# Mixture-of-experts segments put in two fixed phases, and 40 of 64 pick transfers without addition

**Profiler page.** How to read it: one execution, slowest core, us unless ns; L and a number is a source line. 1 busy time by engine, 2 the same in 40 slices (tenths; PEclk the granted TensorE clock), 3 DMA queues, 4 the chain that set the end, 5 groups by cost and what they waited for, 6 DMA issues and landing times.

```text
span 544.4 us, 8708 instructions
## 1 busy us (share of the span) xinstructions
PE 365.7 (67%) x1732; PEld 242.7 (45%) x1735; DVE 371.3 (68%) x968; ACT 281.2 (52%) x668; POOL 273.3 (50%) x203
## 2 busy tenths in 40 slices
PE   6565576776666355768613899999999999990000
PEld 3222232322222123346612688888877777770000
DVE  3887799999999879998589677777744444440000
ACT  3859556665553169642256576766755555550000
POOL 5320685655665025310002776666250476888885
PEclk9868699998999757569555799999999999996555
DMA  8998995000000010000840689888776889996555
GB/s 241 315 326 318 384 388 206 1 1 1 0 1 0 1 39 0 2 1 0 258 130 24 193 276 285 247 271 273 215 190 187 208 191 229 226 222 123 69 80 123
DMA packets 69027, 85.02 MB, mean 156 GB/s; under 512 B 7578, under 2 KB 50290, under 8 KB 68978
## 3 DMA queue, kind: packets, MB, share of 16 engines
q1 hardware_dynamic: 56370, 65.57, 36.7%
q0 software_dynamic: 12608, 18.91, 17.9%
HBM read 48.67 MB, written 35.78 MB: 155 GB/s over the span
## 4 chain that ended last, share of the span: by engine, by line
PE 40%; DVE 29%; issue 11%; POOL 5%; ACT 4%; DMA 4%; POOLq 3%; SPq 2%; DVEq 0%; ACTq 0%
PE ps L1295 13%; PE ps L1314 9%; DVE big L523 7%; DVE big L535 5%; POOL xt L406 5%; PE ps L1124 3%; PE ps L1305 3%; PE ps L1283 3%; POOLq L401 2%; PE ps L1106 2%; DMA g<-in_L_ffn_w_dram 2%; DMA wgate<-in_L_ffn_w_gate_dram 2%; DVE big L446 2%; PE ps L1231 1%; PE ps L1081 1%
## 5 line engine op out<-in xcount | busy, mean ns | idle before, releaser
L406 POOL DMA_INDIRECT xt<-y_dram,g x64 | 98.6, 1541 | 56.7 <-SPq L300 40.1
L1295 PE MATMUL ps<-w,area 128*128 x508 | 107.8, 335 | 1.0 <-ACT area L1015 0.4
L368 POOL TENSOR_TENSOR big<-w,big 128x1024 f32<-128x1024 f32 x32 | 75.2, 2352 | 63.4 <-ACT w L905 40.3
L394 POOL DMA_INDIRECT area<-y_dram,g x64 | 60.7, 949 | 67.5 <-DVE g L770 40.3
L810 DVE SCALAR_TENSOR_TENSOR area<-ps,area 128x96 f32<-128x96 f32 x127 | 40.3, 318 | 76.3 <-ACT area L1021 73.2
L1295 PEld LDWEIGHTS ps<-w,area 128*128 128x128 f32 x508 | 81.9, 191 | 14.0 <-issue 12.3
L523 DVE TENSOR_TENSOR_SCAN big<-ps,big 128x1024 f32<-128x1024 f32 x32 | 72.9, 2279 | 2.8 <-ACT ps L897 2.8
L1124 PE MATMUL ps<-big,ident 128*128 128x512 f32 x128 | 63.2, 617 | 1.3 <-DVE big L535 1.3
L1314 PE MATMUL ps<-g,area 96*128 96x256 f32 x202 | 63.5, 396 | 0.4 <-DMA g<-in_L_ffn_w_dram 0.3
L1015 ACT COPY area<-big 128x257 f32 x127 | 52.0, 409 | 15.7 <-issue 10.6
L1021 ACT ACTIVATE area<-ps 128x96 f32<-128x96 f32 x127 | 31.5, 248 | 27.5 <-PE ps L1295 27.1
(11 more groups left out here) (259 smaller groups left out, 624.5 us busy)
## 6 DMA issues: line engine op xcount, KB each, us to landing
y_dram<-w SPq DMA_DIRECT2D x2, 8192.0 KB, 34.7
y_dram<-area SPq DMA_DIRECT2D x64, 256.0 KB, 3.5
w<-in_L_ffn_w_dram SPq DMA_DIRECT2D x16, 768.0 KB, 9.6
g<-in_L_ffn_w_dram SPq DMA_DIRECT2D x101, 96.0 KB
ctxT<-in_L_ffn_w_dram SPq DMA_DIRECT2D x26, 96.0 KB
area<-in_L_ffn_w_dram SPq DMA_DIRECT2D x2, 1024.0 KB, 10.5
xt<-in_x_dram SPq DMA_DIRECT2D x1, 1024.0 KB, 5.8
y_dram<-area SPq DMA_DIRECT2D x1, 1024.0 KB, 5.5
```

Source lines behind the costliest of these rows:

```text
L368: pool.tensor_tensor(pair(lb[2 + m % 2]), bsb[m % 2].unsqueeze(1).broadcast_to([P, NH, 512]), du[:, :, 512 * c:512 * c + 512], ALU.mult).t ...
L394: pool.indirect_dma_start(g_buf[j % GATHERS], None, rows, bass.IndirectOffsetOnAxis(ap=idx[:, j:j + 1], axis=0)).then_inc(gathered[j % GAT ...
L406: pool.indirect_dma_start(xt[:, t, :], None, y_dram, bass.IndirectOffsetOnAxis(ap=slot[:, n:n + 1], axis=0), compute_op=ALU.add).then_inc( ...
L1295: ins = pe.matmul(ps[:, 2 + i % 2, 0:I2], gs_buf[i % 3][:, k * P:(k + 1) * P], w13[:, bass.ds(e * (KH * I2) + k * I2, I2)], start=k == 0, ...
```

**Timings so far.**

| | us |
|---|---|
| time, median of 3 runs | 549.58 |
| lowest and highest run | 548.19, 551.7 |
| the profiled execution, its own time | 546.21 |
| its span in the profile | 544.4 |

**Reference program.**

```python
router_logits = x @ w_gate                       # (1024, 64)
probs = softmax(router_logits)
topk_w, topk_idx = top_k(probs, 8)               # weights of the 8 sum to 1
topk_w = topk_w / sum(topk_w)
combine[token, topk_idx] = topk_w
h = einsum('th,ehd->etd', x, w13)                # 256 -> 2 * 96 for each expert
act = silu(h[..., :96]) * h[..., 96:]
y = einsum('eti,eih->eth', act, w2)              # 96 -> 256
x_out = x_in + einsum('eth,te->th', y, combine)  # x here is layernorm(x_in)
```

**Modification.** The segments are put in a fixed order in two phases. Segment i below 64 is tile i with the expert to whom the tile's first row belongs; TensorE reads the turned tile where it is stored, and ScalarE no longer copies it. Segment 64 + e - 1 is expert e (1 to 63) with the tile in which it begins; here w13 and w2 have fixed addresses and only the tile's offset is in a register, so the copy stays. The numbers of the segments need fewer steps on VectorE, the slots need other ones. Results are all copied by ScalarE in the first phase, and all by VectorE in the second. Of each token's 8 picks the first three add in the transfer as before. The last five (40 of the 64 transfers) go as plain transfers to a part of w13 that no segment needs any more, and VectorE adds them to the output tile; the output is stored after the last of these additions. The diff, cut to its core:

```diff
+    ADDED = 3
+    WB = KH * I2
...
-        token0 = t8[0][:, 0:1]
-        neg_ids = t8[11]
+        tile_first, tile_last, limit, shift, tile_base = (rest[:, i, :] for i in range(2, 7))
+        numbers = small[:, 176:240]
+        neg_ids, tile_at = t8[11], t8[12][:, 0:1]
...
+        picks = w13[:, 0:(K - ADDED) * NT * DM].rearrange("p (k t d) -> p k t d", k=K - ADDED, t=NT)
 
         def y_sem(i):
 
-            return (s["m_y_even"], i // 2 + 1) if i % 2 == 0 else (s["m_y_odd"], i // 2 + 1)
+            return (s["m_y_a"], i + 1) if i < TK else (s["m_y_b"], i - TK + 1)
...
             def load_w2(i):
-                sp.load(expert_of[i % 2], te_row[0:1, i:i + 1])
-                e = sp.snap(expert_of[i % 2], min_val=0, max_val=E - 1)
-                sp.dma_start(w2_buf[i % W2_RING][0:I, :], a["L1_ffn_w2"].rearrange("e p d -> (e p) d")[bass.ds(e * I, I), :]).then_inc(w2_in[i % W2_RING], 16)
+                if i < TK:
+                    sp.load(expert_of[i % 2], te_row[0:1, i:i + 1])
+                    at_ = sp.snap(expert_of[i % 2], min_val=0, max_val=(E - 1) * WB)
+                    w2_rows = a["L1_ffn_w2"].rearrange("e p d -> (e p d)")[bass.ds(at_ * (I * H // WB), I * H)].rearrange("(p d) -> p d", p=I)
+                else:
+                    w2_rows = a["L1_ffn_w2"][i - TK + 1]
+                sp.dma_start(w2_buf[i % W2_RING][0:I, :], w2_rows).then_inc(w2_in[i % W2_RING], 16)
...
-                sp.wait_ge(picked[t], 16 * K)
+                sp.wait_ge(s["out_tile"], t + 1)
                 sp.dma_start(out.rearrange("b (h p) d -> p (b h) d", p=P)[:, t, :], xt[:, t, :]).then_inc(s["stored_out"], 16)
...
+            st.add(pool.iota(tile_at, [[0, 1]], base=0, channel_multiplier=P, allow_small_or_imprecise_dtypes=True))
+            st.add(pool.iota(numbers, [[P, E]], base=TK * P - P, channel_multiplier=0, allow_small_or_imprecise_dtypes=True))
...
                     if k >= 1:
                         pool.wait_ge(picked[t], 16 * k)
-                    pool.indirect_dma_start(xt[:, t, :], None, y_dram, bass.IndirectOffsetOnAxis(ap=slot[:, n:n + 1], axis=0), compute_op=ALU.add
-                                            ).then_inc(picked[t], 16)
+                    where = bass.IndirectOffsetOnAxis(ap=slot[:, n:n + 1], axis=0)
+                    if k < ADDED:
+                        pool.indirect_dma_start(xt[:, t, :], None, y_dram, where, compute_op=ALU.add).then_inc(picked[t], 16)
+                    else:
+                        r = (k - ADDED) * NT + t
+                        pool.wait_ge(s["m_h"], TK + ((r + 1) * DM - 1) // WB)
+                        pool.indirect_dma_start(picks[:, k - ADDED, t, :], None, y_dram, where).then_inc(picked[t], 16)
...
-            st.add(v.tensor_scalar(tile_first, base, 1.0 / P, -FLOOR, ALU.mult, ALU.add))
-            st.link(v.tensor_scalar(tile_last, tend, 1.0 / P, -FLOOR - 1.0 / P, ALU.mult, ALU.add))
-            st.add(v.tensor_scalar(tile_first, tile_first, ROUND, -ROUND, ALU.add, ALU.add))
-            st.add(v.tensor_scalar(tile_last, tile_last, ROUND, -ROUND, ALU.add, ALU.add))
-            st.link(v.tensor_tensor(has, base, tend, ALU.is_lt))
-            st.link(v.scalar_tensor_tensor(out=nseg, in0=tile_last, scalar=1.0, in1=tile_first, op0=ALU.add, op1=ALU.subtract))
-            st.link(v.tensor_tensor(nseg, nseg, has, ALU.mult))
-            st.link(v.tensor_tensor_scan(segend, ones[:, 0:E], nseg, 0.0, ALU.mult, ALU.add))
-            st.link(v.tensor_tensor(seg_off, segend, nseg, ALU.subtract))
-            st.link(v.tensor_tensor(seg_off, seg_off, tile_first, ALU.subtract))
-            st.add(v.memset(doff[:, E - 1:E], 0.0))
-            st.add(v.tensor_tensor(doff[:, 0:E - 1], seg_off[:, 1:E], seg_off[:, 0:E - 1], ALU.subtract))
-            st.link(v.scalar_tensor_tensor(out=has, in0=segend, scalar=token0, in1=ones[:, 0:E], op0=ALU.is_le, op1=ALU.mult, accum_out=t8[4][:, 0:1]))
-            st.link(v.scalar_tensor_tensor(out=nseg, in0=segend, scalar=token0, in1=doff, op0=ALU.is_le, op1=ALU.mult, accum_out=t8[5][:, 0:1]))
-            st.link(v.scalar_tensor_tensor(out=t8[5][:, 1:2], in0=t8[5][:, 0:1], scalar=-1.0, in1=token0, op0=ALU.mult, op1=ALU.add))
-            st.add(v.tensor_scalar(t8[6][:, 0:1], t8[4][:, 0:1], float(E - 1), None, ALU.min))
-            st.add(v.tensor_scalar(t8[6][:, 1:2], t8[5][:, 1:2], float(TK - 1), float(GT), ALU.min, ALU.mult))
-            st.wait()
-            v.sem_inc(s["segs"], 1)
+            st.link(v.scalar_tensor_tensor(out=tile_last, in0=tend, scalar=tile_at, in1=ones[:, 0:E], op0=ALU.is_le, op1=ALU.mult, accum_out=t8[4][:, 0:1]))
+            v.tensor_scalar(t8[6][:, 0:1], t8[4][:, 0:1], float(E - 1), float(WB), ALU.min, ALU.mult).then_inc(s["segs"], 1)
+            st.link(v.tensor_scalar(tile_first, base, 1.0 / P, -FLOOR, ALU.mult, ALU.add))
+            st.link(v.tensor_scalar(tile_first, tile_first, ROUND, -ROUND, ALU.add, ALU.add))
+            v.tensor_scalar(tau_row, tile_first[0:1, :], float(TK - 1), float(GT), ALU.min, ALU.mult).then_inc(s["seg_rows"], 1)
 
             v.wait_ge(s["idx_ps"], 1)
             v.tensor_copy(idx, ps[:, 6, 0:TK]).then_inc(s["idx"], 1)
             v.wait_ge(s["seg_ps"], 1)
-            v.tensor_copy(te_row, ps[0:1, 7, 0:P]).then_inc(s["seg_rows"], 1)
-            v.tensor_copy(tau_row, ps[0:1, 7, P:2 * P]).then_inc(s["seg_rows"], 1)
-
-            st.link(v.tensor_scalar(seg_off, seg_off, float(P), None, ALU.mult))
-            st.link(v.tensor_tensor(probs, mask, seg_off.unsqueeze(1).broadcast_to([P, NT, E]), ALU.mult))
+            v.tensor_copy(te_row[0:1, 0:TK], ps[0:1, 7, 0:TK]).then_inc(s["seg_rows"], 1)
+
+            st.link(v.tensor_scalar(tile_base, tile_first, float(P), None, ALU.mult))
+            st.link(v.tensor_tensor(tile_last, tile_base, base, ALU.is_lt))
+            st.link(v.scalar_tensor_tensor(out=limit, in0=tile_base, scalar=float(P), in1=tile_last, op0=ALU.add, op1=ALU.mult))
+            st.link(v.tensor_tensor(shift, numbers, tile_base, ALU.subtract))
+
+            def each(row):
+                return row.unsqueeze(1).broadcast_to([P, NT, E])
+
+            st.link(v.tensor_tensor(probs, key, each(limit), ALU.is_le))
+            st.link(v.tensor_tensor(probs, probs, each(shift), ALU.mult))
+            st.link(v.tensor_tensor(probs, probs, mask, ALU.mult))
             st.link(v.tensor_tensor(key, key, probs, ALU.add))
             sorted_places()
...
             def gate_up(i):
                 v.wait_ge(s["m_silu"], i + 1)
+                if i < TK:
+                    v.wait_ge(s["m_w"], i + 1)
                 if i >= 2:
                     v.wait_ge(s["m_aT"], i - 1)
-                v.scalar_tensor_tensor(out=act_buf[i % 2], in0=ps[:, 2 + i % 2, I:I2], scalar=gs_buf[i % 3][:, DM:DM + 1], in1=silu_buf[i % 2],
+                v.scalar_tensor_tensor(out=act_buf[i % 2], in0=ps[:, 2 + i % 2, I:I2], scalar=gT_all[:, i, DM:DM + 1] if i < TK else gs_buf[i % 3][:, DM:DM + 1], in1=silu_buf[i % 2],
                                        op0=ALU.mult, op1=ALU.mult).then_inc(s["m_act"], 1)
...
             def take_y(i):
-                if i % 2 == 0:
+                if i >= TK:
                     q = i // 2
                     v.wait_ge(s["m_y_ps"], i + 1)
                     if q >= PAIRS:
                         v.wait_ge(s["landed"], q - PAIRS + 1)
-                    v.tensor_copy(y_buf[q % PAIRS][:, 0:DM], ps[:, 6, 0:H]).then_inc(s["m_y_even"], 1)
+                    v.tensor_copy(y_buf[q % PAIRS][:, (i % 2) * DM:(i % 2 + 1) * DM], ps[:, 6 + i % 2, 0:H]).then_inc(s["m_y_b"], 1)
...
+            for k in range(K - ADDED):
+                together = 4 if k < K - ADDED - 1 else 1
+                for t0 in range(0, NT, together):
+                    tiles_ = slice(t0, t0 + together)
+                    for t in range(t0, t0 + together):
+                        v.wait_ge(picked[t], 16 * (ADDED + k + 1))
+                    ins = v.tensor_tensor(xt[:, tiles_, :], xt[:, tiles_, :], picks[:, k, tiles_, :], ALU.add)
+                    if k < K - ADDED - 1:
+                        st.link(ins)
+                    else:
+                        ins.then_inc(s["out_tile"], 1)
...
             def copy_g(i):
-                act.load(tile_regs[i % 2], tau_row[0:1, i:i + 1])
-                at_ = act.snap(tile_regs[i % 2], min_val=0, max_val=(TK - 1) * GT)
-                act.wait_ge(s["m_gT"], min(i + 1, TK))
-                act.wait_ge(s["m_w"], min(i + 1, TK))
-                if i >= 3:
+                if i >= TK:
+                    act.load(tile_regs[i % 2], tau_row[0:1, i - TK + 1:i - TK + 2])
+                    at_ = act.snap(tile_regs[i % 2], min_val=0, max_val=(TK - 1) * GT)
+                    act.wait_ge(s["m_gT"], TK)
+                    act.wait_ge(s["m_w"], TK)
                     act.wait_ge(s["m_act"], i - 2)
```

(52 more changed lines are left out.)

**Effect.** Change in run time: -0.61%.

The changed kernel takes 546.1 us (median of 16 runs, 542.3 to 547.84) against 549.07 us of the kernel before (16 runs, 546.46 to 551.7): a ratio of 0.9939, 95% interval 0.9919 to 0.996. That is 3 us less, where 29.5 were forecast. The profiled executions stand the other way round (spans of 545.4 us after and 544.4 before) because that of before, at 546.21 us, was 2.9 us quicker than its median, and that of after, at 547.53, was 1.4 us slower than its own.

A forecast was written before the change was run, and what follows sets the result against it. GpSimd's issue of the picks was taken to bound the end, before and after the change. From 549.6 us, 24 for plain picks and 6 for segments came off and 0.5 for the last addition went on: 520 us, range 508 to 534.

The forecast's parts named there:

- GpSimd's issue of picks sets the end: Kernel's end: picks 25 to 64 start 1.84 us apart without a gap, the last at 537.42, after TensorE's end near 490.
- a plain pick takes 1.25 us from start to start, 24 us less for 40: Last 40 picks on GpSimd: 0.95 us, as the token gather, plus 0.30 of issue; 50 us in place of 74.
- results land in time: Condition for the 24 us: TensorE's end, landing and eight last-round picks come to about 505 us, ahead of GpSimd's 515.
- an order that lands the early rounds later: Way to a slower kernel: early rounds some 8 us later, plain picks still 1.54 us; 557 us, slower by over 1% 0.03.
- segments get 0.05 to 0.1 us shorter, 6 us in all: Both phases: no ScalarE copy, less VectorE work in the first, fixed weight addresses in the second; picks some 6 us earlier.
- VectorE's additions hide but for the last: End of the kernel: VectorE's additions run behind the picks; only the last adds time, under half a microsecond.

**Why the prediction was wrong.**

The prediction was 520 us, 508 to 534: 24 us less from 40 plain picks, 6 us less from shorter segments, 0.5 us more for the last addition. The kernel took 546.1 us.

**Main cause.** The new order of the segments releases the first picks 53 us later (443.43 us in place of 390.66), and GpSimd issues its picks in program order, so all 64 stand behind the first. Before the change the first 24 picks had some 30 us of waits among themselves, which the late start swallows, so pick 25, the first plain one, is 22.8 us late (487.78 against 465.01 us): as much as the 40 plain picks save in the profiled executions (21.9 us). With the two phases alone the kernel took 567.25 us against 549.33; with the plain picks alone 532.72; with both 546.1, and 523.83 when nothing but the order in which the picks are issued was changed in it. The gain of the plain picks was real and was spent on the late start.

**Why the first picks are late.** Within an expert the rows stand in the order of the tokens. The second phase takes the rows from an expert's beginning to the end of that tile, that is the rows of low token numbers. Of the rows of tokens 0 to 127, 81% fall into the second phase, of those of the last 128 tokens 14% (worked out from the routing of the inputs). So the first pick of tile 0 reads up to segment 88 of 127, where it had read up to 49. That agrees with the traces. Results are stored in pairs of segments, and the pick starts 10.4 us after the activation of the later one of its pair: segment 89's starts at 433.08 us after the change, the pick at 443.43. Before it, segment 49's started at 378.23 and the pick 12.4 us later; the other two first picks that had to wait, for segments 55 and 70, started 12.3 and 12.6 us after theirs. A part of this delay is the kernel's own: SyncE notes a pair as landed only just before it stores the third pair after it. The pair of segments 88 and 89 is stored at 436.60 us and, with the 3.6 us that such a store takes as a median, lands near 440.2, some 3 us before the pick (an estimate; an earlier note was not tried).

**That GpSimd's issue of picks sets the end** was right: in the profile after, the picks follow each other without a gap from 443.43 to 538.31 us, 7 us before the end of the span, while the segments' last activation starts at 478.72.

**That a plain pick takes 1.25 us from start to start, 24 us less for 40** was nearly right: 1.296 us, and 21.9 us less in the trace. The token gather was the right row to take it from. What lengthens a pick by those 0.046 us is told below. In the old segment order the same picks gave only 16.6 us: picks 25 to 41 took 28.0 us there, where 20.7 would do without waits, because they ran into results that were not yet noted as landed.

**That results land in time**, so that the whole saving is on the path, is the step that failed. The prediction tested it for the last round of eight picks alone, by the end of TensorE's work, and took from the trace of before that pick 25 is released near 465 us, even 6 us sooner with quicker segments. It started at 487.78, some 29 us later than that. A new order of the segments was treated as if it only changed their pace. The prediction did name an order that lands the early rounds later, by 8 us, as part of the way to a slower kernel; the effect was there, at 53 us for the first pick and 22.8 for pick 25, and was given no share in the sum.

**That segments get 0.05 to 0.1 us shorter, 6 us in all** was right in sign and useless here. Their end came 10.6 us sooner (478.72 against 489.31 us), but not where it was forecast. In the first phase, which lost ScalarE's copy and some of VectorE's, the pace stayed (1.48 us a segment over segments 5 to 60, before 1.49): from 315 to 385 us TensorE's products with w13 had no idle time before them in either kernel (0.0 us for 188 products), so the copy taken from ScalarE was not what held the segments. In the second it fell from 1.43 us (44 segments between 406 and 469 us) to 1.21 (52). The groups of weight loads in that window show what went: idle time before the loads of the w13 product and of the turned activation. First the kernel before, then the kernel after (count | busy us, mean ns | idle before).

```profile
L1295 PEld LDWEIGHTS ps<-w,area 128*128 128x128 f32 x176 | 28.8, 189 | 8.9 <-issue 7.8
...
L1305 PEld LDWEIGHTS ps<-ident,area 128*96 128x96 f32 x44 | 5.5, 125 | 6.3 <-issue 5.8
```

```profile
L1322 PEld LDWEIGHTS ps<-w,area 128*128 128x128 f32 x207 | 36.2, 189 | 3.5 <-ACT area L1037 0.7
...
L1331 PEld LDWEIGHTS ps<-ident,area 128*96 128x96 f32 x52 | 6.6, 126 | 0.0
```

Of 13.6 us in which TensorE waited for nothing that the profile shows (0.31 us a segment), none is left among the larger causes. That fits the address of w13 that no longer comes from a register, but it does not show it: the address was not tried by itself, the copies of results went to another engine in the same phase, and before the change only every other segment was long (steps of 1.19 and mostly 1.4 to 1.9 us in turn), though each of them took its address from a register.

**That VectorE's additions hide but for the last** was right: the last pick starts 7.1 us before the end of the span, before the change 7.0.

**What to carry to other kernels.**

When a change reorders the work that produces results, work out for the consumers, in the order in which they are issued, which result each waits for and when it lands; looking at the last one proves nothing about the first, and an engine that issues in order is held by its first late one. Such an order can be correlated with the data's layout (here token number with phase), so an average over all rows hides it. Where the issue order is free, sort it by release: that alone was worth 22.3 us, more than the cheaper transfers kept by themselves in the old order (16.6 us). The sorted order was a fixed list for the routing of these inputs; what it gives on other inputs, where the waits would be others, was not measured. Nor was the old order of the segments tried with sorted picks, so what the two phases are worth by themselves stays open.

**What the runs showed of the hardware.**

An indirect transfer of 128 rows of 1 KB costs GpSimd 1.54 us where it adds and 0.95 where it does not, and it is this work, not the bytes moved, that sets the pace of the picks at the end: the next one starts 0.30 us after the work on the last one, and GpSimd's queue moved 18.91 MB in both kernels, in 12,608 packets before and 8,768 after, 96 fewer for each plain pick. On the generation of descriptors the Trainium skill (DMA: Bandwidth & Descriptors, "Anatomy of one DMA — SWDGE (gpsimd) path") says that it is small and variable, and that many can be emitted before the cost shows. Here GpSimd's work on the transfers is not small and bounds the last 95 us before the last pick; the profile does not tell how much of it is the generation of descriptors.

A plain pick that starts while VectorE adds takes longer. VectorE's timeline of the kernel after, with GpSimd's picks of the same moment behind it:

```profile
499.63 1.22 DVE L847 TENSOR_TENSOR xt<-xt,w 128x1024 f32<-128x1024 f32 x1 [3.97 <-DMA w<-y_dram,g]
504.82 1.22 DVE L847 TENSOR_TENSOR xt<-xt,w 128x1024 f32<-128x1024 f32 x1 [3.97 <-DMA w<-y_dram,g]
```

```profile
499.28 0.95 POOL L421 DMA_INDIRECT w<-y_dram,g  x1 [0.30 <-issue]
500.53 1.15 POOL L421 DMA_INDIRECT w<-y_dram,g  x1 [0.30 <-issue]
501.98 0.95 POOL L421 DMA_INDIRECT w<-y_dram,g  x1 [0.30 <-issue]
...
505.74 1.13 POOL L421 DMA_INDIRECT w<-y_dram,g  x1 [0.30 <-issue]
```

The pick that starts during an addition of four tiles takes 1.13 to 1.23 us, eight times in the run, and its neighbours 0.95: some 1.7 us in all. The Trainium skill (SBUF — State Buffer, "SBUF: two separate sides") says that GpSimd and VectorE share a pair of ports that one of them holds for a whole instruction, also where VectorE has two inputs in SBUF and GpSimd's instruction reads SBUF. That GpSimd cannot write descriptors meanwhile it says of VectorE's two-port modes. The trace agrees with the first in kind, as the additions have both inputs in SBUF; no run here separates this cause from another.
